# Another order for the projections and first scores of the first attention

**Profile.** One profiled execution on the slowest core, in us unless ns is written; L12 is line 12 of the kernel. 1 busy time (PEld: TensorE's weight loads), 2 busy tenths in 40 slices (PEclk: granted clock), 3 DMA queues, 4 the chain that ended last, 5 costly groups with the idle time before them and its releaser, 6 DMA issues.

```text
span 368.9 us, 5643 instructions; the slowest of 8 cores (346.1 to 368.9 us)
## 1 busy us (share of the span) xinstructions
PE 261.9 (71%) x1861; PEld 211.1 (57%) x1861; DVE 217.2 (59%) x1125; ACT 99.1 (27%) x288; POOL 26.8 (7%) x67
## 2 busy tenths in 40 slices
PE   5889999999999999989899000000035158899982
PEld 5576668888989987659778000000034116799861
DVE  0346552445323345543826689999999888554464
ACT  1347660323111156654142310000000000141460
POOL 2000000100000163001001200000000000000600
PEclk9888888888888888889999655555558555999997
DMA  7998998000000391000000000000010000000000
GB/s 190 279 330 245 343 325 230 0 0 2 0 0 2 99 300 59 0 2 3 0 2 4 5 18 9 1 1 0 4 24 12 0 0 3 0 2 1 2 1 9
DMA packets 12000, 23.10 MB, mean 63 GB/s; under 512 B 3385, under 2 KB 5569, under 8 KB 11586
## 3 DMA queue, kind: packets, MB, share of 16 engines
q1 hardware_dynamic: 11970, 22.73, 20.7%
HBM read 22.04 MB, written 0.07 MB: 60 GB/s over the span
## 4 chain that ended last, share of the span: by engine, by line
PE 54%; DVE 30%; issue 7%; DMA 3%; ACT 3%; POOL 2%; SPq 1%; POOLq 0%; DVEq 0%; ACTq 0%
PE bank L663 9%; PE bank L293 8%; PE bank L351 7%; DVE arena L1177 7%; DVE best L1173 6%; PE bank L649 5%; DVE best L1167 4%; PE bank L362 4%; DVE arena L1348 3%; PE bank L381 3%; DMA arena<-w_wq 2%; PE bank L1440 2%; PE bank L1451 2%; PE bank L400 2%; ACT probs L437 2%
## 5 line engine op out<-in xcount | busy, mean ns | idle before, releaser
L293 PE MATMUL bank<-ident 128*128 128x128 f32 x352 | 52.9, 311 | 72.1 <-DVE arena L1177 70.0
L293 PEld LDWEIGHTS bank<-ident 128*128 128x128 f32 x352 | 49.6, 223 | 73.7 <-issue 70.4
L351 PE MATMUL bank<-work 128*128 128x256 f32 (+1 forms) x160 | 36.6, 438 | 0.0
L663 PE MATMUL bank<-xnT,arena 128*128 128x256 f32 x128 | 35.2, 439 | 0.0
L1167 DVE TENSOR_TENSOR best<-arena 64x16 f32<-64x16 f32 x158 | 26.6, 169 | 8.0 <-DMA arena<-arena 2.3
L663 PEld LDWEIGHTS bank<-xnT,arena 128*128 128x128 f32 x128 | 27.7, 222 | 4.9 <-DVE work L730 0.3
L437 ACT ACTIVATE probs<-logit,nmx 128x256 f32<-128x256 f32 x48 | 24.0, 501 | 21.7 <-DVE nmx L476 12.9
L351 PEld LDWEIGHTS bank<-work 128*128 128x128 f32 (+1 forms) x160 | 25.9, 213 | 6.9 <-issue 2.6
L1177 DVE TENSOR_TENSOR_SCAN arena<-best,arena 64x17 f32<-64x17 f32 x158 | 29.3, 185 | 0.1
L362 PE MATMUL bank<-ident,probs 128*128 128x128 f32 x160 | 25.3, 303 | 2.9 <-ACT probs L437 1.7
L286 POOL TENSOR_TENSOR rstd<-ve,neghalf 128x2 f32<-128x2 f32 (+1 forms) x8 | 5.2, 648 | 294.9 <-DVE ve L277 294.9
(11 more groups left out here) (290 smaller groups left out, 403.1 us busy)
## 6 DMA issues: line engine op xcount, KB each, us to landing
arena<-w_g SPq DMA_DIRECT2D x1, 2176.0 KB, 11.5
arena<-w_u SPq DMA_DIRECT2D x1, 2176.0 KB, 18.2
arena<-w_d SPq DMA_DIRECT2D x1, 2176.0 KB, 23.1
arena<-w_w SPq DMA_DIRECT2D x1, 2048.0 KB, 18.9
arena<-w_gate SPq DMA_DIRECT2D x1, 1792.0 KB, 14.4
arena<-w_up SPq DMA_DIRECT2D x1, 1792.0 KB, 19.3
arena<-w_wk SPq DMA_DIRECT2D x1, 512.0 KB, 5.6
arena<-w_wv SPq DMA_DIRECT2D x1, 512.0 KB, 7.0
```

Of the source, the lines that this page charges most:

```text
L293: pe.matmul(bk[:, 0:P], ident[:, :], ident[:, :], start=True, stop=True)
L351: last = pe.matmul(scores_at[u % 4][:, n * S:(n + 1) * S], qh, kh, start=True, stop=True)
L663: last = pe.matmul(bk[n % 2][:, c * S:(c + 1) * S], wt[:, o:o + P], xnT[:, :], start=True, stop=True)
```

**Timings so far.**

| what | before |
|---|---|
| timed runs, median of 3 | 354.86 us (354.83 to 354.89) |
| profiled execution: span of the slowest core, core 4 | 368.9 us |
| spans of the eight cores in that execution | 346.1 to 368.9 us |
| core 3, slowest of cores 0 to 3: span, mean granted clock | 349.1 us, 0.847 |
| core 4: span, mean granted clock | 368.9 us, 0.778 |
| TensorE matmul, busy on core 4 | 261.9 us, 71% |
| VectorE, busy on core 4 | 217.2 us, 59% |
| ScalarE, busy on core 4 | 99.1 us, 27% |
| chain that ended last, by engine, core 4 | TensorE 54%, VectorE 30%, DMA 3%, ScalarE 3% |

**Computes.**

```python
# per batch element: x, ctx are 256 x 128
xn = layernorm(x)
for h in range(16):
    q, k, v = xn @ Wq[h], ctx @ Wk[h], ctx @ Wv[h]      # 256 x 64 each
    p = softmax(q @ k.T * 64 ** -0.5, axis=-1)          # 256 x 256
    y += (p @ v) @ Wo[h]
x = x + y + bias                                        # then a feed-forward layer, and so on
```

**Modification.** The keys are projected first, as before. Then `x` is transposed and the queries are projected, into the banks `bO` and `bT` (`K_BANKS` are `bS` and `bT`). The attention loop starts with the scores of pairs 0 and 1; inside its round `p == 1`, after the scores of pair 1, the values are projected into `bT` and `bO`. The values' copies out of PSUM stand on ScalarE between the exponentials of pair 0 and pair 1, and on VectorE after the maxima of pair 1. The five `keep_warm` matmuls after the queries are gone. The queries' weights are now loaded ahead of the values' weights, each with a semaphore of its own.

```diff
@@ att_pe @@
+                    else:
+                        l0_scores_ready(pe, p)
...
+                if wide and p == 1:
+                    l0_values_pe(pe)
+                    pe.wait_ge(sm_["p0_act"], 5)
                 if 1 <= p <= NP:
                     for g in (2 * p - 2, 2 * p - 1):
                         pe.wait_ge(sm_[a + "_exp"], g + 1)
+                        if wide and g == 1:
+                            pe.wait_ge(sm_["p0_dve"], 5)
...
+                        if c == 0:
+                            pe.wait_ge(sm_["p0_act"], 6)
+                            pe.wait_ge(sm_["p0_dve"], 6)
@@ att_act @@
+                if wide and p == 0:
+                    l0_values_act(act)
@@ att_dve @@
+                if wide and p == 1:
+                    l0_values_dve(dve)
@@ l0_pe @@
-            for f in range(4):
-                heads(f, w0[1], ctb)
-            for f in range(4, 8):
-                room(f)
-                pe.wait_ge(sm_["ld_q0"], 16 * 2)
-                t, j = (f - 4) // 2, f % 2
-                pe.matmul(banks[f % 4][:, :], ctb[:, t * P:(t + 1) * P], w0[2][:, j * 512:(j + 1) * 512],
-                          start=True, stop=True).then_inc(sm_["p0_full"], 1)
+            for n in range(4):
+                heads(K_BANKS[n], n, w0[1], ctb)
             ln_pe(pe, 0, bO[0], 0, 3)
             pe.wait_ge(sm_["xnT_ready"], 1)
-            for f in range(8, 12):
-                heads(f, w0[0], xnT)
-            keep_warm(pe, bO[0], 5)
-
-            pe.wait_ge(sm_["p0_act"], 6)
-            pe.wait_ge(sm_["p0_dve"], 6)
+            pe.wait_ge(sm_["ld_q0"], 16)
+
+            pe.wait_ge(sm_["p0_act"], 2)
+            pe.wait_ge(sm_["p0_dve"], 2)
+            for n in range(4):
+                heads(Q_BANKS[n], n, w0[0], xnT)
             att_pe(pe, "a0")
...
+        K_BANKS = [*bS, *bT]
+        Q_BANKS = [*bO, *bT]
+        V_BANKS = [*bT, *bO]
...
+        def l0_values_pe(pe):
+            pe.wait_ge(sm_["ld_v0"], 16)
+            for n in range(4):
+                if n == 0:
+                    pe.wait_ge(sm_["p0_act"], 4)
+                if n == 1:
+                    pe.wait_ge(sm_["p0_dve"], 4)
+                t, j = n // 2, n % 2
+                pe.matmul(V_BANKS[n][:, :], ctb[:, t * P:(t + 1) * P], w0[2][:, j * 512:(j + 1) * 512],
+                          start=True, stop=True).then_inc(sm_["p0_full"], 1)
...
+        def l0_values_act(act):
+            for n in (0, 2):
+                act.wait_ge(sm_["p0_full"], 8 + n + 1)
+                act.copy(V[:, n * 512:(n + 1) * 512], V_BANKS[n][:, :]).then_inc(sm_["p0_act"], 1)
...
+        def l0_values_dve(dve):
+            for n in (1, 3):
+                dve.wait_ge(sm_["p0_full"], 8 + n + 1)
+                dve.tensor_copy(V[:, n * 512:(n + 1) * 512], V_BANKS[n][:, :]).then_inc(sm_["p0_dve"], 1)
@@ sync @@
-            load("ld_q0", (w0[2], w["wv0"]), (w0[0], w["wq0"]))
+            load("ld_q0", (w0[0], w["wq0"]))
+            load("ld_v0", (w0[2], w["wv0"]))
```

More of the change, by code:

```diff
@@ L194, in build @@
         names = """
-            ld_x ld_ctx ld_k0 ld_q0 ld_o0 ld_small ld_f0 ld_l1 ld_f1 ld_late ld_f2
+            ld_x ld_ctx ld_k0 ld_q0 ld_v0 ld_o0 ld_small ld_f0 ld_l1 ld_f1 ld_late ld_f2
             consts ident_zero stored
@@ L543, in l0_pe @@
         def l0_pe(pe):
-            banks = [*bS, *bT]
             keep_warm(pe, bT[1], 6)
@@ L547, in l0_pe, with heads @@
             pe.wait_ge(sm_["ld_k0"], 16)
[L549 to L554, removed]
-                room(f)
+            def heads(bk, n, wt, src):
                 for c in range(2):
-                    o = ((f % 4) * 2 + c) * P
-                    last = pe.matmul(banks[f % 4][:, c * S:(c + 1) * S], wt[:, o:o + P], src[:, :],
-                                     start=True, stop=True)
+                    o = (n * 2 + c) * P
+                    last = pe.matmul(bk[:, c * S:(c + 1) * S], wt[:, o:o + P], src[:, :], start=True, stop=True)
                 last.then_inc(sm_["p0_full"], 1)
-            for f in range(4):
-                heads(f, w0[1], ctb)
-            for f in range(4, 8):
-                room(f)
-                pe.wait_ge(sm_["ld_q0"], 16 * 2)
-                t, j = (f - 4) // 2, f % 2
-                pe.matmul(banks[f % 4][:, :], ctb[:, t * P:(t + 1) * P], w0[2][:, j * 512:(j + 1) * 512],
-                          start=True, stop=True).then_inc(sm_["p0_full"], 1)
+            for n in range(4):
+                heads(K_BANKS[n], n, w0[1], ctb)
             ln_pe(pe, 0, bO[0], 0, 3)
             pe.wait_ge(sm_["xnT_ready"], 1)
-            for f in range(8, 12):
-                heads(f, w0[0], xnT)
-            keep_warm(pe, bO[0], 5)
-            pe.wait_ge(sm_["p0_act"], 6)
-            pe.wait_ge(sm_["p0_dve"], 6)
+            pe.wait_ge(sm_["ld_q0"], 16)
[3 more added lines that the diff above has]
+                heads(Q_BANKS[n], n, w0[0], xnT)
             att_pe(pe, "a0")
@@ new lines, in l0_scores_ready @@
+        def l0_scores_ready(pe, p):
+            if p == 0:
+                pe.wait_ge(sm_["p0_act"], 3)
+            elif p == 2:
+                pe.wait_ge(sm_["p0_dve"], 3)
+            elif p == 4:
+                pe.wait_ge(sm_["p0_act"], 4)
+            elif p == 6:
+                pe.wait_ge(sm_["p0_dve"], 4)
[3 more added lines that the diff above has]
+                if n == 0:
+                    pe.wait_ge(sm_["p0_act"], 4)
+                if n == 1:
+                    pe.wait_ge(sm_["p0_dve"], 4)
+                t, j = n // 2, n % 2
+                pe.matmul(V_BANKS[n][:, :], ctb[:, t * P:(t + 1) * P], w0[2][:, j * 512:(j + 1) * 512],
+                          start=True, stop=True).then_inc(sm_["p0_full"], 1)
@@ L601, in l0_act @@
         def l0_act(act):
[L602 to L606, removed]
+            for n in (0, 2):
+                act.wait_ge(sm_["p0_full"], n + 1)
+                act.copy(kT[:, n * 512:(n + 1) * 512], K_BANKS[n][:, :]).then_inc(sm_["p0_act"], 1)
             ln_act_copy(act, 0)
-            for f in (8, 10):
-                drain(f)
+            for n in (0, 2):
+                act.wait_ge(sm_["p0_full"], 4 + n + 1)
+                act.mul(qT[:, n * 512:(n + 1) * 512], Q_BANKS[n][:, :], HS0 ** -0.5).then_inc(sm_["p0_act"], 1)
@@ L613, in l0_dve @@
             ln_dve(dve, link, 0)
[L615 to L621, removed]
+            for n in (1, 3):
+                dve.wait_ge(sm_["p0_full"], n + 1)
+                dve.tensor_copy(kT[:, n * 512:(n + 1) * 512], K_BANKS[n][:, :]).then_inc(sm_["p0_dve"], 1)
@@ L622, in l0_dve @@
+            for n in (1, 3):
+                dve.wait_ge(sm_["p0_full"], 4 + n + 1)
+                dve.tensor_scalar(qT[:, n * 512:(n + 1) * 512], Q_BANKS[n][:, :], HS0 ** -0.5, None,
+                                  ALU.mult).then_inc(sm_["p0_dve"], 1)
             att_dve(dve, link, "a0", None, None)
```

**Forecast.** TensorE was taken to bound the kernel where the change acts; keys' end to third scores would fall from 13.41 to 11.40 us, 2.0 us less, with later work moving up whole: 352.8 us, range 351.7 to 354.0.

**After the run.** Run time went down by 0.58%.

| what | before | after |
|---|---|---|
| timed runs, median (lowest to highest), 4 runs each | 354.88 us (354.83 to 355.02) | 353.14 us (352.61 to 353.30) |
| ratio, 95% interval | | 0.9942 (0.9917 to 0.9967) |
| profiled execution: own time beside span of its slowest core | none on record, 368.9 us | 353.11 us, 351.3 us (core 5) |
| matmul busy, slowest core of the profile | 261.9 us, 71% | 246.3 us, 70% |
| chain that ended last: TensorE, VectorE, ScalarE, DMA | 54%, 30%, 3%, 3% | 53%, 31%, 4%, 2% |

A forecast was written before the change was run, and what follows sets the result against it.

The forecast's parts named there:

- What bounds the stretch: On core 3, TensorE through the matmuls of keys, values and queries, left only for the first row maxima and exponentials.
- Where the gain comes from: Between the queries' end and the third pair's scores, work fills a 5.58 us latency; no real work leaves TensorE.
- The terms up to the third pair's scores: From keys' end: x transposes with filler 0.89, queries 3.51, scores 2.17, values 3.43, two heads' transposes 1.40: 11.40 us.
- What the loop gives back: Exponentials, 0.97 us a head, run under the values; pair 1's come behind the values' copies, perhaps costing one or two tenths.
- The loads: On core 0 values waited for queries' weights until 11.36 us; it may gain over 3 us, but the slowest core decides.
- The way to a slower end: Queries, now second, might still get the low clock: 3.15 us more, ending near 356.0 us; slower had chance 0.06.

**Why the prediction was right, and where it missed.**

The forecast was 352.8 us, a gain of 2.1 us, by a stretch shorter by 2.0 us on the core whose keys end late. The time was 353.14 us, 1.74 us below the kernel before by the medians (ratio 0.9942, interval 0.9917 to 0.9967), and 2.6 us below it in a second session on another chip (ratio 0.9927, 0.9900 to 0.9954). **The main cause is the shorter way through the first attention: from the keys' end to the end of its output projection TensorE took 42.93 us instead of 44.85 us.** The gain has two parts of about one microsecond each. With the early start of the scores alone, in the old order and without the five filler matmuls whose results nobody reads, the stretch was 43.75 us, 1.10 us less. With everything else of the change kept but the values put back ahead of the scores, it was 43.98 us, so that their place inside the loop is worth 1.05 us. The two were measured from opposite ends and add up to 2.15 us, 0.23 us more than both together gave.

Point by point:

- *What bounds the stretch.* The forecast had TensorE bound it, except for the first row maxima and exponentials. Held: with the values inside that wait the stretch was 1.05 us shorter than with the values ahead of it. The chain also leaves TensorE near the loop's end, for the last exponentials, which the forecast did not name: 48.43 to 50.49 us on core 3 before, 44.96 to 47.02 us on core 5 after, so the change left that wait as it was.
- *Where the gain comes from.* This step missed in part. The forecast said that the change puts work into a latency of 5.58 us between the queries' end and the scores of the third pair. 1.10 us of that was no latency of data: TensorE ran five filler matmuls and waited for the copy of all query banks, and a kernel that drops only this gains 1.10 us with every projection where it was. The sum had left the filler out, so its size was right; only its cause was not.
- *The terms up to the third pair's scores.* The forecast was 11.40 us; the trace has 10.92 us (keys' end at 12.35, third scores at 23.27). The transposes of the first two heads took 0.80 us of the path (from the values' end at 22.47 to 23.27), not 1.40: the forecast took one head's four transposes, run alone in 0.66 us, twice, while all eight now run in one row behind the values. Scores were 0.24 us shorter; queries and values were 0.17 and 0.20 us longer.
- *What the loop gives back.* The forecast was one or two tenths, put down to the values' copies on ScalarE. This step failed in mechanism and size. From the third scores to the stretch's end the kernel took 32.01 us (23.27 to 55.28) against 31.51 us before (27.23 by the timeline, to 58.74): 0.50 us lost. The copies were done 0.77 us before the exponentials of pair 1 started; those waited until TensorE, busy with the values, had transposed pair 0 and so freed their buffers. With the transposes put between two halves of the values the exponentials started 1.72 us sooner and the stretch fell to 42.22 us, though both copies still stood on ScalarE in that round, one of them now behind these exponentials. From the keys' end to the third scores it was 13.34 us before (27.23 - 13.89) and 10.92 us after: 2.42 us came off, not 2.0. The loop gave 0.50 us of that back, where the 352.8 us had left nothing for the loop. The two misses nearly cancelled, so that the sum came out better than its parts is luck.
- *The loads.* The forecast gave the values' wait for the queries' weights no weight, since the slowest core's keys end after those weights land. Held: with only a semaphore of its own for the values' weights the stretch stayed at 44.87 us. On a core whose keys ended early, at 10.11 us, the kernel after took 42.93 us as well. Core 0 of the kernel before, with its keys' end at 9.58 us, took 48.72 us: its values waited until 11.50 us for the queries' weights and then took 5.37 us instead of 3.43 us, at a granted clock of 0.65 from 11.50 to 14.00 us. The gain there is 5.8 us, over 3 us as forecast, but such a core does not set the time.
- *The way to a slower end.* It was that the queries, now second, might run at the keys' low pace, for 3.15 us more. They took 3.68 us on all eight cores of the profile after, right after keys that had taken 6.14 us on core 5. That the clock held the keys back is not shown: the granted clock on record is 1.00 during the keys of core 3 before, though they took 6.66 us for what the queries did in 3.51 us.

**What to carry to other kernels.**

On an engine whose program is one ordered stream, an exposed latency is filled by placing independent work in the instruction stream right behind the instruction that starts the latency; but first look whether part of it is filler or a wait wider than the data needs, which costs no reordering to remove (1.10 of 1.92 us here). What is placed there also delays whatever stands behind it: here the transposes that free the exponentials' two buffers, and splitting the filling work around them was worth another 0.71 us. Judge a small change by a stretch between two fixed points of one engine, on cores at the same clock: it repeated to 0.03 us over cores with late keys and over sessions where whole times moved by several microseconds.

**What the runs showed of the hardware.**

The cores of one execution did not have one clock. The windows view of the profile after, for the same stretch of cores 5 and 7 (columns: stretch, length, busy time and count of each engine, granted clock, DMA share, GB/s):

```profile
core 5: us, PE busy (x) PEld busy (x) DVE busy (x) ACT busy (x) POOL busy (x), PEclk, DMA share, GB/s
...
292.00:320.00 28.00, 26.97 (x200) 25.28 (x201) 12.56 (x48) 6.42 (x21) 0.56 (x1) 0.81 0.00 1
```

```profile
core 7: us, PE busy (x) PEld busy (x) DVE busy (x) ACT busy (x) POOL busy (x), PEclk, DMA share, GB/s
...
292.00:320.00 28.00, 26.57 (x216) 25.23 (x214) 13.31 (x55) 6.23 (x21) 5.62 (x15) 1.00 0.01 1
```

Core 5 was granted 0.81 in this stretch while core 7, of the same die, had 1.00; their spans were 351.3 and 342.6 us, of which 2.2 us lay in the different ends of the keys (12.35 and 10.11 us). The Trainium skill, "TensorE: Matmul & The Clock Gate", section "Seeing it yourself", describes a peak-current limit that takes a whole die to 13/16 of the clock (81.2%) under dense matmuls. The share agrees with the 0.81 of this trace; that the whole die is taken does not, as cores 5 and 7 differ, and the measurement decides.

Unexpected as well was how far apart the cores stand before the stretch begins: the 16 rows of the keys took 3.69 us on core 7 and 6.14 us on core 5 of one execution. That difference, 2.45 us, is larger than the whole gain of the change. The granted clock on record is 1.00 during the keys on both cores, so its cause stays open.
